# Experts in pairs with three adds per pair, and all 64 experts written out

### Which function is being tuned?

```
se, st, sw = flat_e[order], flat_t[order], flat_w[order]
rank = arange(A) - starts[se];  valid = rank < 160
buf  = zeros(64, 160, 128).at[se, rank].set(x[st], mode='drop')
x1, x2 = split(einsum('ech,efh->ecf', buf, expert_w1), 2)
out  = einsum('ecf,ehf->ech', x1 * silu(x2), expert_w2)
y    = where(valid, out[se, rank] * sw, 0)
combined = zeros(T, 128).at[st].add(y)
result = x + shared_out + combined
```

### What does the change do?

Two experts now share a turn. The first 128 rows of each keep a buffer and an add of their own; the last 32 rows of both (the tail) share a 64-row buffer, one transpose each way and one add. So a pair has three adds (128, 64 and 128 rows) for four of 80 before. The second sum moves from `acc1` into the second half of a longer `out`, so that the tail add can reach both: `second` holds 0 for its first 32 rows and the offset `SECOND` for the other 32. Buffers and weights are eight experts deep instead of four. Row loads are four DMAs per pair instead of two, and the gates and token numbers are copied once per pair in seven small instructions. `experts` writes out all 64 experts, with constants in place of loop registers, on every engine.

```diff
-ZROWS = 76
+ZROWS = 64
+TAIL = CAP - P
+PAIR = 2 * CAP
+TURN = 8
+PAIRS = TURN // 2
+SECOND = TOKENS + SPARE
...
-    acc1 = nc.dram_tensor("acc1", [TOKENS + SPARE, DIM], F32, kind="Internal").ap()
...
-        EWT = sb("EWT", [P, STEP, EW])
-        er = sb("er", [HALF, STEP, 2, ROW])
-        tok4 = sb("tok4", [HALF, STEP, 2])
-        gate4 = sb("gate4", [HALF, STEP, 2])
-        xeT = sb("xeT", [P, 2, CAP])
+        EWT = sb("EWT", [P, TURN, EW])
+        erm = sb("erm", [P, TURN, ROW])
+        ert = sb("ert", [2 * TAIL, PAIRS, ROW])
+        tokm = sb("tokm", [P, TURN], I32)
+        tokt = sb("tokt", [2 * TAIL, PAIRS], I32)
+        second = sb("second", [2 * TAIL, 1], I32)
+        gatem = sb("gatem", [P, TURN])
+        gatet = sb("gatet", [2 * TAIL, PAIRS])
+        xeT = sb("xeT", [P, 2, PAIR])
         sil4 = sb("sil4", [P, 2, FCH * CAP])
         g4 = sb("g4", [P, 2, FCH * CAP])
-        yT = sb("yT", [P, 2, CAP])
-        yr = sb("yr", [HALF, STEP, 2, DIM])
+        yT = sb("yT", [P, 2, PAIR])
+        yrm = sb("yrm", [P, TURN, DIM])
+        yrt = sb("yrt", [2 * TAIL, PAIRS, DIM])
...
-            rest = (TOKENS + SPARE) // ZROWS
-            sp.dma_start(acc1.rearrange("(n p) c -> p n c", p=ZROWS),
+            rest = (SPARE + SECOND) // ZROWS
+            sp.dma_start(out[TOKENS:2 * SECOND, :].rearrange("(n p) c -> p n c", p=ZROWS),
                          blank[0:ZROWS, 0, 0:DIM].unsqueeze(1).to_broadcast([ZROWS, rest, DIM])).then_inc(s_fill, 16)
-            sp.dma_start(out[TOKENS:TOKENS + SPARE, :].rearrange("(h p) c -> p h c", h=2), blank[:, :, 0:DIM])\
-                .then_inc(s_fill, 16)
             with sp.Fori(1, BATCHES // 2) as k:
...
             def load_expert(e, i, after):
                 if after:
 
-                    sp.wait_ge(e_yTp, e - STEP + 1)
+                    sp.wait_ge(e_yTp, e - TURN + 1)
                 sp.dma_start(EWT[:, i, :], ew[e]).then_inc(w_in[i], 16)
 
             def load_rows(e, i):
-                sp.dma_start(er[:, i, :, :], slots[bass.ds(e * CAP, CAP), :].rearrange("(h p) c -> p h c", h=2))\
-                    .then_inc(r_in[i], 16)
-
-            for i in range(STEP):
+                for h in range(2):
+                    sp.dma_start(erm[:, i + h, :], slots[bass.ds((e + h) * CAP, P), :]).then_inc(r_in[i // 2], 16)
+                    sp.dma_start(ert[h * TAIL:(h + 1) * TAIL, i // 2, :],
+                                 slots[bass.ds((e + h) * CAP + P, TAIL), :]).then_inc(r_in[i // 2], 16)
+
+            for i in range(TURN):
                 load_expert(i, i, False)
             ov = out[0:TOKENS, :].rearrange("(n p) c -> p n c", p=P)
 
@@ -399,22 +410,23 @@
 
             for i in range(RING):
                 sp.wait_ge(b_scat[i], 16 * (TOPK * TILES // RING + 1))
-            for i in range(STEP):
+            for i in range(0, TURN, 2):
                 load_rows(i, i)
             for p in range(2):
                 store(chunks - 2 + p, p)
-            with sp.Fori(1, EXPERTS // STEP) as k:
-                for i in range(STEP):
-                    load_expert(k * STEP + i, i, True)
-
-                    sp.wait_ge(e_xTp, (k - 1) * STEP + i + 1)
-                    sp.wait_ge(e_row, (k - 1) * STEP + i + 1)
-                    load_rows(k * STEP + i, i)
+            for k in range(1, EXPERTS // TURN):
+                for i in range(TURN):
+                    load_expert(k * TURN + i, i, True)
+                    if i % 2 == 0:
+
+                        sp.wait_ge(e_xTp, k * PAIRS + i // 2 - PAIRS + 1)
+                        sp.wait_ge(e_row, k * PAIRS + i // 2 - PAIRS + 1)
+                        load_rows(k * TURN + i, i)
...
-            def add(e, i, k):
-                if not (isinstance(e, int) and e < 2):
-
-                    pool.wait_ge(e_add[i % 2], 32 * (2 * k + i // 2))
-
-                wait_apart(pool, s_blank, e_y, e + 1)
-                for h in range(2):
-                    acc = out if i % 2 == 0 else acc1
-                    pool.indirect_dma_start(
-                        acc, bass.IndirectOffsetOnAxis(ap=tok4[:, i, h:h + 1].bitcast(I32), axis=0),
-                        yr[:, i, h, :], None, bounds_check=last_row, oob_is_err=True,
-                        compute_op=ALU.add).then_inc(e_add[i % 2], 16)
+            def accumulate(values, tokens):
+                return pool.indirect_dma_start(out, bass.IndirectOffsetOnAxis(ap=tokens, axis=0), values, None,
+                                               bounds_check=last_row, oob_is_err=True, compute_op=ALU.add)
+
+            def add(q, i):
+
+                if not (isinstance(q, int) and q == 0):
+                    pool.wait_ge(e_addm[0], 16 * q)
+                    pool.wait_ge(e_addt, 16 * q)
+                wait_apart(pool, s_blank, e_y, 2 * q + 1)
+                accumulate(yrm[:, 2 * i, :], tokm[:, 2 * i:2 * i + 1]).then_inc(e_addm[0], 16)
+                if not (isinstance(q, int) and q == 0):
+                    pool.wait_ge(e_addm[1], 16 * q)
+                wait_apart(pool, s_blank, e_y, 2 * q + 2)
+                accumulate(yrt[:, i, :], tokt[:, i:i + 1]).then_inc(e_addt, 16)
+                accumulate(yrm[:, 2 * i + 1, :], tokm[:, 2 * i + 1:2 * i + 2]).then_inc(e_addm[1], 16)
 
 
             for p in range(2):
                 pool.wait_ge(d_st[p], 16 * (TOKENS // BANK // 2))
-            for i in range(STEP):
-                add(i, i, 0)
-            with pool.Fori(1, EXPERTS // STEP) as k:
-                for i in range(STEP):
-                    add(k * STEP + i, i, k)
-            for p in range(2):
-                pool.wait_ge(e_add[p], 32 * (EXPERTS // 2))
+            for q in range(EXPERTS // 2):
+                add(q, q % PAIRS)
+            for s in (*e_addm, e_addt):
+                pool.wait_ge(s, 16 * (EXPERTS // 2))
 
             pool.dma_start(out[0:TOKENS, :].rearrange("(p r) c -> p (r c)", p=P),
-                           acc1[0:TOKENS, :].rearrange("(p r) c -> p (r c)", p=P),
+                           out[SECOND:SECOND + TOKENS, :].rearrange("(p r) c -> p (r c)", p=P),
                            accum_op=ALU.add, max_dma_last_dim=4096).then_inc(f_add, 16)
...
+            def rows_in(q, turn, i):
+
+                pe.wait_ge(r_in[i], 64 * (turn + 1))
+                if not (isinstance(q, int) and q == 0):
+                    pe.wait_ge(e_xT, q)
+                tr(ps[:, 0, 0:P], erm[:, 2 * i, 0:DIM], ident)
+                tr(ps[:, 0, P:P + 2 * TAIL], ert[:, i, 0:DIM], ident[0:2 * TAIL, 0:2 * TAIL])
+                tr(ps[:, 0, P + 2 * TAIL:PAIR], erm[:, 2 * i + 1, 0:DIM], ident).then_inc(e_xTp, 1)
+
+            def step(e, q, i, k, lo, hi):
+                p, a = i % 2, (i // 2) % 2
                 if lo <= 0 <= hi:
-                    pe.wait_ge(e_xT, e + 1)
+                    pe.wait_ge(e_xT, q + 1)
                     pe.wait_ge(w_in[i], 16 * (k + 1))
                     if not (isinstance(e, int) and e < 2):
                         pe.wait_ge(e_g, e - 1)
                     for f0, bank in ((FFN, 3), (0, 1)):
                         for j in range(FCH):
                             last = mm(ps[:, bank + p, j * CAP:(j + 1) * CAP], EWT[:, i, f0 + j * P:f0 + (j + 1) * P],
-                                      xeT[:, p, :], start=True, stop=True)
+                                      xeT[:, a, p * CAP:(p + 1) * CAP], start=True, stop=True)
                         last.then_inc(e_h, 1)
-                if lo <= -1 <= hi:
-                    i1 = (i + 1) % STEP
-                    pe.wait_ge(r_in[i1], 16 * (k + 1 + (i + 1) // STEP))
-                    if not (isinstance(e, int) and e < 0):
-                        pe.wait_ge(e_xT, e + 1)
-                    for h in range(2):
-                        last = tr(ps[:, 0, h * HALF:(h + 1) * HALF], er[:, i1, h, 0:DIM], ident[0:HALF, 0:HALF])
-                    last.then_inc(e_xTp, 1)
+                if lo <= -2 and p == 0:
+                    rows_in(q + 1, k + (i + 2) // TURN, (i // 2 + 1) % PAIRS)
...
-                    if not (isinstance(e, int) and e < 3):
-                        pe.wait_ge(e_y, e - 2)
-                    for h in range(2):
-                        last = tr(ps[0:HALF, 6, h * P:(h + 1) * P], yT[:, p, h * HALF:(h + 1) * HALF], ident)
-                    last.then_inc(e_yp, 1)
+                    if not (isinstance(e, int) and e < 4):
+                        pe.wait_ge(e_y, e - 3)
+                    if p == 0:
+                        tr(ps[:, 6, 0:DIM], yT[:, 1 - a, 0:P], ident).then_inc(e_yp, 1)
+                    else:
+                        tr(ps[:, 7, DIM:2 * DIM], yT[:, 1 - a, P + 2 * TAIL:PAIR], ident)
+                        tr(ps[0:2 * TAIL, 7, 0:DIM], yT[:, 1 - a, P:P + 2 * TAIL], ident).then_inc(e_yp, 1)
...
+            def rows_in(q, a):
+                act.wait_ge(e_xTp, q + 1)
+                act.activation(xeT[:, a, :], ps[:, 0, 0:PAIR], ACT.Copy).then_inc(e_xT, 1)
...
```

(117 more changed lines are left out.)

### What did one profiled run look like?

How to read it: one execution, slowest core, us unless ns; L and a number is a source line. 1 busy time by engine, 2 the same in 40 slices (tenths; PEclk the granted TensorE clock), 3 DMA queues, 4 the chain that set the end, 5 groups by cost and what they waited for, 6 DMA issues and landing times.

```text
span 724.4 us, 14696 instructions
## 1 busy us (share of the span) xinstructions
PE 595.9 (82%) x3892; PEld 494.8 (68%) x3892; DVE 390.6 (54%) x1735; ACT 299.1 (41%) x810; POOL 488.8 (67%) x479
## 2 busy tenths in 40 slices
PE   4998879999899999986959990798988788888810
PEld 3877757887688778774826660798878778877810
DVE  3899857888788788864654330143333334333310
ACT  2656555666566566643522220133333333333300
POOL 3666530777777777777777777077777777777770
PEclk9999999999999999998989996799999999999965
DMA  8997203656555433335000110398998899999736
GB/s 253 276 212 142 81 30 109 167 171 177 175 166 166 121 111 96 98 90 178 2 1 16 45 29 0 85 243 237 216 224 211 201 229 216 226 226 210 164 24 117
DMA packets 96759, 103.95 MB, mean 143 GB/s; under 512 B 15397, under 2 KB 83622, under 8 KB 96716
## 3 DMA queue, kind: packets, MB, share of 16 engines
q1 hardware_dynamic: 71356, 88.12, 42.7%
q0 software_dynamic: 25360, 15.36, 14.0%
HBM read 77.94 MB, written 44.90 MB: 170 GB/s over the span
## 4 chain that ended last, share of the span: by engine, by line
POOL 32%; PE 26%; issue 20%; DMA 12%; DVE 6%; ACT 2%; POOLq 0%; DVEq 0%; SPq 0%; ACTq 0%
POOL slots L472 18%; PE ps L606 8%; PE ps L630 8%; POOL out L492 7%; POOL acc L492 6%; DMA out<-yr,tok 5%; DMA acc<-yr,tok 5%; PE ps L624 4%; PE ps L535 1%; DMA bo_all<-bo 1%; PE ps L714 1%; PE ps L699 1%; POOL rs L452 1%; DVE X L930 1%; DVE rsn L904 1%
## 5 line engine op out<-in xcount | busy, mean ns | idle before, releaser
L472 POOL DMA_INDIRECT slots<-rows,idx x256 | 249.3, 974 | 94.8 <-issue 76.5
L492 POOL DMA_INDIRECT out<-yr,tok x64 | 89.4, 1397 | 46.5 <-issue 20.0
L714 PE MATMUL ps<-xeT,EWT 128*128 128x160 f32 x768 | 117.0, 303 | 0.4 <-ACT xeT L869 0.4
L630 PE MATMUL ps<-V,pT 128*128 128x128 f32 (+1 forms) x832 | 100.6, 278 | 10.2 <-ACT pT L825 10.2
L714 PEld LDWEIGHTS ps<-xeT,EWT 128*128 128x128 f32 x768 | 107.8, 192 | 1.1 <-ACT xeT L869 0.6
L606 PE MATMUL ps<-KT,q2T 128*128 128x512 f32 (+1 forms) x256 | 104.7, 532 | 3.9 <-ACT pe L843 3.9
L492 POOL DMA_INDIRECT acc<-yr,tok x64 | 89.3, 1395 | 26.6 <-issue 16.3
L630 PEld LDWEIGHTS ps<-V,pT 128*128 128x128 f32 (+1 forms) x832 | 97.1, 194 | 10.7 <-ACT pT L825 10.7
L731 PE MATMUL ps<-g,EWT 128*128 128x160 f32 x384 | 67.9, 313 | 25.5 <-DVE g L1154 25.5
L1168 DVE COPY tok<-er 80x2 f32<-80x2 f32 x64 | 11.6, 181 | 128.6 <-DMA acc<-yr,tok 66.2
L731 PEld LDWEIGHTS ps<-g,EWT 128*128 128x128 f32 x384 | 53.9, 190 | 31.8 <-DVE g L1154 31.5
(11 more groups left out here) (131 smaller groups left out, 999.9 us busy)
## 6 DMA issues: line engine op xcount, KB each, us to landing
EWT<-ew SPq DMA_DIRECT2D x64, 576.0 KB, 4.3
KT<-ctxT SPq DMA_DIRECT2D x16, 800.5 KB, 4.7
V<-ctxN SPq DMA_DIRECT2D x16, 768.0 KB
slots<-blank SPq DMA_DIRECT2D x2, 3860.0 KB
er<-slots SPq DMA_DIRECT2D x64, 120.6 KB
slots<-rows,idx POOLq DMA_INDIRECT x256
acc<-blank SPq DMA_DIRECT2D x1, 2128.0 KB
out<-pe SPq DMA_DIRECT2D x8, 256.0 KB, 2.2
```

The costliest lines, as they stand in the source:

```text
L472: pool.indirect_dma_start(slots, bass.IndirectOffsetOnAxis(ap=idx[:, r, k:k + 1], axis=0), rows[:, r, :], None, bounds_check=last_slot, oo ...
L492: pool.indirect_dma_start(acc, bass.IndirectOffsetOnAxis(ap=tok4[:, i, h:h + 1].bitcast(I32), axis=0), yr[:, i, h, :], None, bounds_check= ...
L630: last = mm(ps[:, 6, 0:DIM], pT[0:w, o, n * P:(n + 1) * P], V[0:w, before_batch, n, :], start=(n == 0), stop=(n == KCH - 1))
L714: last = mm(ps[:, bank + p, j * CAP:(j + 1) * CAP], EWT[:, i, f0 + j * P:f0 + (j + 1) * P], xeT[:, p, :], start=True, stop=True)
```

### How long did it take before?

| what | before |
|---|---|
| median of 3 runs | 721.9 us |
| the profiled execution: its time, its span | 726.33 us, 724.4 us |
| busy over the span: TensorE, weight loads, VectorE, ScalarE, GpSimd | 82%, 68%, 54%, 41%, 67% |
| stretch 440 to 500 us: TensorE, GpSimd busy; granted clock; DMA share | 41.58, 32.65 us; 0.81; 0.56 |
| stretch 560 to 620 us: TensorE, GpSimd busy; granted clock; DMA share | 50.89, 45.69 us; 1.00; 0.91 |
| stretch 700 to 724 us: TensorE, GpSimd busy; DMA share | 0.00, 5.55 us; 0.56 |

### Faster or slower?

The edit cost 1.4% of the run time.

The changed kernel takes 731.84 us (median of 4 runs, 729.07 to 732.39) against 722.06 us for the kernel before (717.27 to 724.89): the ratio is 1.0135, with a 95% interval of 1.0075 to 1.0195. It is 9.8 us slower. The profiled execution took 732.39 us with a span of 730.6 us; that of before lay 4.3 us above its median, so the two traces differ by 6.2 us only. The medians stand; where the time went is read from the traces.

What follows compares the result with a forecast made beforehand. The prediction took the expert stage's chain of GpSimd adds and their landings, some 7.3 us a pair, to bound the kernel. 722 - 7 (loop gaps) - 3 (weight blocks) + 4 (later landing) = 716 us, range 699 to 735.

Steps and rivals of the forecast that it cites:

- issues of 128 rows cost what those of 80 do: GpSimd's adds in the expert stage: three take 5.1 us a pair for 6.8 before, if rows don't set the cost.
- the ring of waits: Expert stage: GpSimd's adds, their landing and the restart of the next add, 7.2 to 7.3 us a pair in both kernels.
- landing of 128 rows takes 0.1 to 0.2 us more: Expert stage: 128-row adds behind the tail land that much later, costing 4 us over 32 pairs.
- writing out gives back some 7 us: Expert stage: GpSimd's issue gaps average 0.37 us where 0.30 is bare; without loop turns some 7 us are won.
- eight weight blocks at the start give 3 us: Start of the expert stage: eight weight blocks in place of four gain perhaps 3 us.
- The strongest other side: 128-row adds issue or land 0.5 us later in each of 32 turns; with half the gains 733 us; slower: 0.27.
- the three adds' gain: Expert stage: GpSimd issues three adds a pair for four, but the fourth was off the path, so dropping it wins nothing.
- loop gaps: Expert stage: GpSimd's gaps between issues beyond the bare 0.30 us, some 7 us, gone with the loop's turns.

### Why was the prediction wrong?

The prediction was 716 us, a gain, with a range of 699 to 735; the time was 731.8 us, inside the range, but the kernel got slower, not faster. The main cause: in the pair form the odd expert's add of 128 rows, sharing the DMA engines with the weight loads, lands late (5.65 us after its issue began), and the next pair's tail add waits for it. A pair of experts took 7.68 us in the loaded stretch where single experts in the same written-out form took 7.07. With the experts written out but single, the kernel took 717.3 us; with pairs, 731.8. With the weight loads left out, the changed kernel took 681.4 us and the kernel before 709.1 us, so it is not the pair form alone that costs, but its adds behind the loads. Against the kernel before, a looped one, this cost was about made up by what writing out and the faster last turns gave: from the first add to the last both took 232 us. What is left of the loss between the two traces (6.2 us) is mostly the second cause, a drain of GpSimd at the end, 6.16 us for 1.71, a fixed 4.45 us.

- **That issues of 128 rows cost what those of 80 do.** Nearly right: 1.55 us against 1.40. GpSimd's time for the adds fell from 178.7 to 144.9 us.
- **That the ring of waits is 7.2 to 7.3 us in both kernels.** This step failed, on both sides. By ring the prediction meant the path from an add over its landing to the next add that must wait for it. For the kernel before it was built on one turn, and its own terms don't add up to 7.3: two issues with their gap (3.1), a landing 4.3 us after them and a restart of 0.8 are 8.2 us, and that turn did take 8.3 us, longer than most. On average an expert's adds landed 4.26 and 4.47 us after the start of the later issue (5.74 in that turn), and the next add started 0.84 us or more after that. So ring (1.70 + 4.47 + 0.84 = 7.0 us) and GpSimd's four issues (6.80 us) were about level, and the measured 7.29 us lies a little over both, as now the one and now the other came last. GpSimd did not wait for the adds alone, as I had said; it was nearly full. For the changed kernel the ring was drawn through the tail add's landing, as 1.7 + 1.4 + 4.1 us, with no restart. That path took 6.57 us. The one that sets the pace leads through the odd expert's main add: 1.73 + 5.65 + 0.27 = 7.65 us.
- **That landing of 128 rows takes 0.1 to 0.2 us more.** This term was mis-sized, and it decides. The odd expert's main add landed in 5.65 us, 1.18 more than the odd expert's adds of before (4.47) and 0.9 more than those of single experts written out (4.67 and 4.82). With the main adds cut to 80 rows, the odd one landed 0.66 us sooner (0.54 for pairs well inside the loads), and the pair took 7.16 us. With the loads gone, 128 rows landed in 3.55 us. So rows and loads make it late together; the part that the cut did not take back goes with the add's place behind two others, the deeper prefetch of weights or the pair form's other traffic, which no run separates. The Trainium skill, DMA: Bandwidth & Descriptors, section Queues, rings and completion order, says that each DMA engine takes turns between the queues that have work, a packet at a time; an add with more rows then stands behind more packets of the loads, which fits 5.65 against 3.55 us, though no run here changes the turns themselves.
- **That writing out gives back some 7 us.** Right in direction, and two thirds of the size: alone it gave a ratio of 0.9936 (0.9906 to 0.9966), 4.6 us. In pairs it gave some 3.7 us (735.6 looped, 731.8 written out), which lies within the noise of the two ratios (1.0179 and 1.0135, each to 0.5 or 0.6%). Instructions fetched through the stage cost nothing that shows.
- **That eight weight blocks at the start give 3 us.** Not seen: the first add came 20.60 us after the last scatter instead of 19.40. TensorE's first transpose of expert rows already came 6.1 us after it instead of 4.5, with four row loads in place of two for a pair; that these loads are the reason was not tried.
- **What was left out.** The drain. Nothing in the trace of before pointed to it, since it took 1.71 us in all single forms. It came with the pair form in all six kernels of it, with or without loops, loads and the last transfer, and cutting rows of the main adds and nothing else took it from 6.16 to 5.14 us. So the adds of that form bear on it; how, stays open.
- **The strongest other side**, adds of 128 rows that land 0.5 us later by their rows, had the right path, from tail add through odd main add and back, and gave 733 us. Beside single experts written out, the turn grew by 0.61 us, for the reason given there. It deserved more than a chance of 0.27: the three adds' gain was off the path by my own account, and only loop gaps stood against it. That its 733 us lies so near 731.8 is in part luck, since it had neither the drain nor the faster last turns.

What three adds do bring is seen where the loads have ended: 5.57 us a pair over the last five, for 7.15 before, about 8 us in all. That pays for most of what the 26 loaded turns cost, 9.5 us more than before (7.72 us on average from the first add on, for 7.35). The two waits themselves have to stay as long as two adds may meet on a token: the Trainium skill, DMA: Bandwidth & Descriptors, section Rules for kernel authors, says that an accumulating DMA reads its destination and writes it later, so that another write in between is lost. No run here tried that.

### What carries over to other kernels?

Fewer, larger indirect adds shorten the issuing engine's time, but if the next add must wait for the last one's landing, it is the landing that counts, and it grows with the rows of an add while other transfers fill the DMA engines. Read landing times over the whole stage and for each kind of add, not from one turn, and from each add's own semaphore. Then add up every path that leads back to the same add, and hold the engine's own issues beside them: when two are about level, taking one down moves nothing. A change in two parts is worth taking apart, since here writing out won 4.6 us and pairing lost some 14.

### What did the runs show of the hardware?

- GpSimd's last DRAIN took 1.71 us after 128 adds of 80 rows and 6.16 us after 96 adds of 128, 64 and 128 rows (5.14 us with 80, 64 and 80), the same to the nanosecond over four kernels with quite different loads.
- An indirect add into DRAM landed in 3.0 us for 80 rows and 3.4 to 3.6 us for 128 with the weight loads left out, and in 4.3 to 5.0 and 4.9 to 5.7 us with them (means of a kernel, from the start of the issue to the last of its 16 semaphore events). With the loads spread out, so that the DMA engines were busy for 0.57 to 0.60 of the time, 128 rows landed in 3.4 us.
- A wait for an earlier add costs time after it has landed: 0.26 us at the least where GpSimd's add itself carries the wait and the code is written out, 0.75 us for the even main add, which has more waits before it, and 0.84 us in the looped kernel before.
